# A four-layer residual kernel: the RNN moved from one to four steps behind the LSTM, with one product for the h of four tokens

### Which function is being tuned?

```python
x = x + lstm(x, cond)     # L0: z = x_t Wx + b + h Wh; c = f*c + i*g; h = o*tanh(c)
x = x + rnn(x, cond)      # L1: h = tanh(x_t Wx + b + h Wh)
x = x + moe(x, cond)      # L2: gate from means over all tokens, top 2 of 4, experts 256-1024-256 with gelu
x = x + lstm(x, cond)     # L3: as L0, other weights
```

### What does the change do?

The RNN lags four steps. At every fourth step PE multiplies the LSTM's h of four tokens in one group of eight matmuls with 64 columns; the RNN's own h is still multiplied token by token with 16. The ring of f16 h grows from two to eight tokens. Three more steps follow the recurrence in which the RNN ends alone; the products for the logits' sums and some expert products are put there. The last tokens enter the logits one by one as the RNN gives them.

```diff
--- before.py
+++ after.py
@@ -43,7 +43,9 @@
 GATE_COLUMN = (3, 1, 0, 2)
 CANDIDATE = 3
 BLOCK = 32
-RNN_LAG = 1
+
+RNN_BATCH = 4
+RNN_LAG = RNN_BATCH
 
 GROUP = 2
 
@@ -56,7 +58,7 @@
 
 ROOM_FIRST = 6
 ROOM_SECOND = 7
-ROOM_LAST = 4
+ROOM_TRAIL = 3
 MIDDLE_ROOMS = (8, 12, 7)
 WARM_PRODUCTS = 13
 H_SCALE = 256.0
@@ -118,8 +120,8 @@
         return sum(e in ACTIVE[b_] for b_ in range(c))
 
 
-    DRAIN = T
-    SECOND = T + len(MIDDLE_ROOMS) - 1
+    DRAIN = T + RNN_LAG - 1
+    SECOND = DRAIN + len(MIDDLE_ROOMS) - 1
     UNITS = SECOND + T
     L3_STEP = T - BLOCK
 
@@ -130,16 +132,16 @@
 
     def other_products(u):
         if u < DRAIN:
-            return (u % LAID == RNN_LAG) + 2 * (first_h3_at(u) is not None)
+            return (u % RNN_BATCH == 0) + (u % LAID == RNN_LAG % LAID) + 2 * (first_h3_at(u) is not None)
         slot = (u - SECOND) % BLOCK
         return 4 * (x_products_3_at(slot) is not None) + 2 * (slot == 1)
 
     def room(u):
         if DRAIN <= u <= SECOND:
             return MIDDLE_ROOMS[u - DRAIN]
-        if u == T - 1:
-            return ROOM_LAST
-        return max((ROOM_FIRST - (u % 4 == 3) if u < SECOND else ROOM_SECOND) - other_products(u), 0) if u > 0 else 0
+        if T <= u < DRAIN:
+            return ROOM_TRAIL if u > T else 0
+        return max((ROOM_FIRST if u < SECOND else ROOM_SECOND) - other_products(u), 0) if u > 0 else 0
 
 
 
@@ -321,7 +323,8 @@
         xz = sb("xz", [P, 2, HALVES, BLOCK, GATES, B])
 
         h_seq = sb("h_seq", [P, BLOCK, HALVES, B])
-        h16 = sb("h16", [P, 2, HALVES, PARTS, B], F16)
+
+        h16 = sb("h16", [P, LAID, HALVES, PARTS, B], F16)
         zs = sb("zs", [P, HALVES, GATES, B])
 
         cell = sb("cell", [P, HALVES, 1 + GATES, B])
@@ -591,7 +594,7 @@
                     if s == max(xT_unit[k], 0) + 1:
                         load_x(k + 1)
                 store_fills(s)
-                if slot == 2 and 0 < n < BLOCKS - 1:
+                if slot == RNN_LAG + 1 and 0 < n < BLOCKS - 1:
                     load_xz(n + 1)
                 if s == L3_STEP - 1:
                     sp.dma_start(wx[:], L3_Wh.rearrange("(k p) n -> p k n", p=P)).then_inc(wh3_in, 16)
@@ -625,7 +628,7 @@
             sp.wait_ge(z_ready, HALVES * z_before(T))
             load_expert(0, E)
             load_weighted(0)
-            for u in range(DRAIN, SECOND):
+            for u in range(T, SECOND):
                 store_experts(u)
             for s in range(T):
                 n, slot = divmod(s, BLOCK)
@@ -683,7 +686,7 @@
                         for gate in range(GATES):
                             c = gate_column(gate, m)
                             for a in range(PARTS):
-                                last = mm(zp[:, gate], w16[:, a, k, c:c + P], h16[:, (step - 1) % 2, k].rearrange("p a b -> p (a b)"),
+                                last = mm(zp[:, gate], w16[:, a, k, c:c + P], h16[:, (step - 1) % LAID, k].rearrange("p a b -> p (a b)"),
                                           False, k == a == 1)
                         if k == 1:
                             last.then_inc(z_ready, 1)
@@ -728,10 +731,12 @@
                 if r == 2 * HALVES - 1:
                     last.then_inc(fill_ps, 1)
 
-            def rnn_step(slot, parity, t, c):
-                if t > 0 and (slot % LAID == 0 or t == T - 1):
+            def rnn_x_parts(slot, parity, t, c):
+
+
+                if t > 0:
                     pe.wait_ge(rnn_zs_ready, t)
-                if t == T - 1:
+                if t == T - RNN_BATCH:
                     pe.wait_ge(h_ready, HALVES * T)
                 if slot % LAID == 0:
                     if slot == 0 and c == 0:
@@ -743,12 +748,19 @@
                     out_z = z1[:].rearrange("p (n a b) -> p n a b", a=PARTS, b=B)[:, 0:LAID * HALVES, 0]
                     mm(out_z, ident_z[:], rnn_xz[:, parity, slot:slot + LAID].rearrange("p t m b -> p (t m) b"),
                        True, False)
-                z = rnn_z_of(slot)
+                first = slot % LAID
+                zb = z1[:].rearrange("p (n m c) -> p n m c", m=HALVES, c=PARTS * B)[:, first:first + RNN_BATCH]
                 for k in range(HALVES):
+                    of_batch = h16[:, first:first + RNN_BATCH, k].rearrange("p t a b -> p t (a b)")
                     for m in range(HALVES):
                         for a in range(PARTS):
-                            last = mm(z[:, m].rearrange("p a b -> p (a b)"), w1_16[:, a, 0, k, m * P:(m + 1) * P],
-                                      h16[:, t % 2, k].rearrange("p a b -> p (a b)"), False, t == 0 and k == a == 1)
+                            last = mm(zb[:, :, m], w1_16[:, a, 0, k, m * P:(m + 1) * P], of_batch, False, False)
+                return last
+
+            def rnn_step(slot, parity, t, c):
+                if t % RNN_BATCH == 0:
+                    last = rnn_x_parts(slot, parity, t, c)
+                z = rnn_z_of(slot)
                 if t > 0:
                     pe.wait_ge(rnn_h_ready, t)
                     for k in range(HALVES):
@@ -918,20 +930,22 @@
                     max_row(2)
                 if s == L3_STEP + 12:
                     max_spread(2)
-                if s == T - 1:
+                if s == T:
                     pe.wait_ge(h0_copied, 1)
                     logits_of_sums()
-                if s < T:
+                    for slot in (BLOCK - 2, BLOCK - 1):
+                        for k in range(HALVES):
+                            mm(logits, h_seq[:, slot, k], span_w[:, 3, k], False, False)
+                if s >= T:
+
+                    for k in range(HALVES):
+                        mm(logits, rnn_h[:, r[1], r[0] - 1, k], span_w[:, 2, k], False, False)
+                if s < DRAIN:
                     expert_products(s)
 
-            for slot in (BLOCK - 2, BLOCK - 1):
-                for k in range(HALVES):
-                    mm(logits, h_seq[:, slot, k], span_w[:, 3, k], False, False)
             pe.wait_ge(rnn_tanh, T)
-            for slot in (BLOCK - 2, BLOCK - 1):
-                for k in range(HALVES):
-                    last = mm(logits, rnn_h[:, (BLOCKS - 1) % 2, slot, k], span_w[:, 2, k], False,
-                              slot == BLOCK - 1 and k == 1)
+            for k in range(HALVES):
+                last = mm(logits, rnn_h[:, (BLOCKS - 1) % 2, BLOCK - 1, k], span_w[:, 2, k], False, k == 1)
             last.then_inc(logits_ps, 1)
             expert_products(DRAIN)
 
@@ -1323,11 +1337,11 @@
 
                 dve.wait_ge(cell_tanh, HALVES * step + m + 1)
                 nc.vector.tensor_tensor(h_seq[:, slot, m], o_scaled[:, m], tanh_c[:, m], ALU.mult).then_inc(h_parts, 1)
-                nc.vector.tensor_tensor(h16[:, step % 2, m, 0], o_scaled[:, m], tanh_c[:, m], ALU.mult).then_inc(h_parts, 1)
+                nc.vector.tensor_tensor(h16[:, step % LAID, m, 0], o_scaled[:, m], tanh_c[:, m], ALU.mult).then_inc(h_parts, 1)
 
             def h_low(step, slot, m):
                 dve.wait_ge(h_parts, PARTS * (HALVES * step + m + 1))
-                nc.vector.tensor_tensor(h16[:, step % 2, m, 1], h_seq[:, slot, m], h16[:, step % 2, m, 0],
+                nc.vector.tensor_tensor(h16[:, step % LAID, m, 1], h_seq[:, slot, m], h16[:, step % LAID, m, 0],
                                         ALU.subtract).then_inc(h_ready, 1)
 
             def lstm_step(step, slot, rnn):
@@ -1585,9 +1599,9 @@
                                          h_seq[:, of_block.start:BLOCK - 2].rearrange("p t h b -> p (h b) t"),
                                          AX_X).then_inc(last_sums_ready, 1)
                 if s == T - 2:
-                    dve.wait_ge(rnn_tanh, LAST)
+                    dve.wait_ge(rnn_tanh, T - RNN_LAG - 1)
                     nc.vector.reduce_sum(last_sums[:, 2],
-                                         rnn_h[:, (BLOCKS - 1) % 2, of_block.start:BLOCK - 2
+                                         rnn_h[:, (BLOCKS - 1) % 2, of_block.start:BLOCK - RNN_LAG - 1
                                                ].rearrange("p t h b -> p (h b) t"),
                                          AX_X).then_inc(last_sums_ready, 1)
                 if s == T - 5:
@@ -1612,8 +1626,11 @@
                 r = rnn_at(s)
                 if lstm:
                     lstm_step(s, slot, r)
-                elif r is not None:
+                else:
                     rnn_sum(*r)
+                    if r[2] < T - 1:
+                        rnn_high(*r)
+                        rnn_low(*r)
                 if s == 0:
                     split_rnn_low()
                 prepare_gate(s)
@@ -1626,15 +1643,15 @@
                     take_fill(*fill)
                 if lstm and slot == HALF_BLOCK:
                     start_x1(n, 0)
-                if lstm and slot == HALF_BLOCK + 1:
+                if lstm and slot == HALF_BLOCK + RNN_LAG:
                     end_x1(n, 0)
-                if lstm and slot == HALF_BLOCK + 2:
```

(5 more changed lines are left out.)

### What did one profiled run look like?

The page is one execution under the profiler, slowest core; times in us unless marked ns, Lnnn a source line. Parts: engine busy times, 40 slices in busy tenths (PEclk is TensorE's granted clock), DMA queues, the critical chain, the costliest instruction groups (busy, mean ns, idle before and its releaser), DMA issues.

```text
span 1358.8 us, 59691 instructions
## 1 busy us (share of the span) xinstructions
PE 1266.3 (93%) x23987; PEld 1122.5 (83%) x23987; DVE 1117.7 (82%) x8298; ACT 723.4 (53%) x2866; POOL 0.4 (0%) x5
## 2 busy tenths in 40 slices
PE   9999999999999999999999999999999999986443
PEld 8778789999999999999888888888888888875432
DVE  5798888888888888888887878888787888878775
ACT  4555555556555555565536555555555555553442
POOL 0000000000000000000000000000000000000000
PEclk8898999999999999999999999999999999996555
DMA  5353111010100101001021010010101001010000
GB/s 165 103 196 142 65 66 48 11 49 11 50 11 19 50 11 50 11 11 42 11 72 49 10 49 25 14 45 10 57 10 49 25 13 54 10 64 2 10 2 9
DMA packets 28609, 57.88 MB, mean 43 GB/s; under 512 B 3160, under 2 KB 12972, under 8 KB 27564
## 3 DMA queue, kind: packets, MB, share of 16 engines
q1 hardware_dynamic: 28180, 54.03, 11.7%
q10 hardware_dynamic: 152, 0.04, 0.0%
HBM read 34.67 MB, written 19.40 MB: 40 GB/s over the span
## 4 chain that ended last, share of the span: by engine, by line
PE 82%; DVE 15%; ACT 2%; issue 1%; DVEq 0%; POOLq 0%
PE z_half L648 30%; PE down L648 20%; PE up L648 20%; PE z_rnn L648 8%; PE bulk L648 3%; DVE prod L1308 2%; DVE cell L1314 2%; ACT cell L1018 2%; DVE h L1330 2%; DVE zs L1302 2%; DVE h_seq L1325 2%; DVE o_scaled L1319 1%; DVE h L1326 1%; DVE rnn_zs L1358 0%; DVE y L1384 0%
## 5 line engine op out<-in xcount | busy, mean ns | idle before, releaser
L648 PEld LDWEIGHTS z_half<-h,wh 128*128 128x128 f16 x16320 | 458.2, 97 | 169.5 <-DVE h L1330 143.1
L648 PE MATMUL z_half<-h,wh 128*128 128x16 f16 x16320 | 490.8, 170 | 81.7 <-DVE h L1330 79.9
L1018 ACT ACTIVATE cell<-zs 128x32 f32<-128x32 f32 x1020 | 215.1, 230 | 398.2 <-DVE zs L1302 397.7
L648 PE MATMUL up<-x,up_w 128*128 128x256 f32 (+1 forms) x1352 | 317.1, 360 | 0.0
L648 PE MATMUL down<-hid,down_w 128*128 128x256 f32 (+1 forms) x1346 | 316.0, 360 | 0.0
L1302 DVE TENSOR_REDUCE zs<-z_half 128x32 f32<-128x64 f32 x1020 | 211.4, 224 | 125.0 <-PE z_half L648 118.1
L1045 ACT ACTIVATE tanh_c<-cell 128x8 f32<-128x8 f32 x1024 | 214.7, 210 | 168.1 <-DVE cell L1314 128.3
L648 PEld LDWEIGHTS up<-x,up_w 128*128 128x128 f32 x1352 | 230.0, 191 | 21.2
L648 PEld LDWEIGHTS down<-hid,down_w 128*128 128x128 f32 x1346 | 228.2, 190 | 20.7
L1308 DVE SCALAR_TENSOR_TENSOR prod<-cell 128x16 f32<-128x16 f32 x1024 | 176.0, 172 | 54.6 <-ACT cell L1018 9.1
L1330 DVE TENSOR_TENSOR h<-h_seq,h 128x8 f16<-128x8 f32 x1024 | 170.5, 166 | 26.7
(11 more groups left out here) (187 smaller groups left out, 725.3 us busy)
## 6 DMA issues: line engine op xcount, KB each, us to landing
expert_out<-y SPq DMA_DIRECT2D x36, 256.0 KB, 2.0
wh<-expert_out SPq DMA_DIRECT2D x28, 256.0 KB, 5.7
x_products<-y SPq DMA_DIRECT2D x12, 512.0 KB, 3.0
xz<-x_products SPq DMA_DIRECT2D x6, 1024.0 KB, 5.0
up_w<-in_L_cond_ew_dram SPq DMA_DIRECT2D x4, 1024.0 KB, 7.9
down_w<-in_L_cond_ew_dram SPq DMA_DIRECT2D x4, 1024.0 KB, 9.7
x_rows<-in_x_dram SPq DMA_DIRECT2D x16, 128.0 KB
wx<-in_L_cond_Wx_dram SPq DMA_DIRECT2D x2, 1024.0 KB, 7.4
```

The source lines that it names most:

```text
L648: return nc.tensor.matmul(out_ap, lhsT, rhs, start=start, stop=stop, skip_group_check=True)
L1018: nc.scalar.activation(cell[:, m, 1:1 + GATES].rearrange("p g b -> p (g b)"), zs[:, m].rearrange("p g b -> p (g b)"), ACT.Tanh, scale=gate ...
```

### What were the times without the change?

| | |
|---|---|
| time, median of 3 runs | 1365.37 us (1361.14 to 1368.66) |
| time of the profiled execution | 1360.92 us |
| its span | 1358.8 us |
| PE busy | 1266.3 us (93%) |
| PE weight load busy | 1122.5 us (83%) |
| DVE busy | 1117.7 us (82%) |
| ACT busy | 723.4 us (53%) |
| chain that ended last | PE 82%, DVE 15%, ACT 2% |

### What was expected?

The prediction took the first pass to be bound by the order of work on PE. Savings of 32 us, less 6 us lost and 2 us net for the trail, gave 24 us: 1341 us, range 1329 to 1355.

### What happened to the run time?

Faster: a run takes 1.2% less time than it did.

| | before | after |
|---|---|---|
| time, median | 1366.88 us (4 runs, 1361.14 to 1368.66) | 1349.88 us (4 runs, 1345.74 to 1351.10) |
| ratio | | 0.9877, 95% interval 0.9839 to 0.9916 |
| time of the profiled execution | 1360.92 us | 1351.10 us |
| its span | 1358.8 us | 1349.0 us |
| PE busy | 1266.3 us | 1247.0 us |

The kernel is 17.0 us faster by the medians, 1.2%. The spans of the two traced executions lie only 9.8 us apart: that of before was faster than all four timed runs, that of after is the slowest of its four.

What follows compares the result with a forecast made beforehand.

Steps and rivals of the forecast that it cites:

- PE as the bound of the first pass: First pass: PE busy 99.94 of 100 us, a step being 2.60 us of PE products with no pause.
- the floor: First-pass recurrence: 1.53 us from sum to h, about 2.3 us with the products ahead; 6 us counted lost, including DVE-bound steps.
- The price of a wide product: RNN's products with the LSTM's h, every fourth step: eight 64-column products take 0.25 to 0.35 us, saving 32 us over 256.
- The trail: After the recurrence: three trailing RNN steps cost 4 us; logits' products and eight expert slots moved there give 2 us back.
- The sum: Whole kernel: 32 us saved, less 6 us lost and 2 us net for trailing steps, gives 24 us.

### Why was the prediction right in direction, and too high in size?

**Main cause, shown.** The kernel gets faster, by 17.0 us of the medians, because the RNN's products with the LSTM's h take less of PE, which set most steps of the first pass: 512 wide products stand in the place of 2048 narrow ones. Its first pass fell from 670.4 to 652.4 us. With the lag and the trail but all the narrow products in place, the kernel took 1363.8 us, no faster than before (1361.1 us on that chip), and its first pass 667.1 us.

**PE as the bound of the first pass: right, but only as far as the loop lets it.** The prediction read a step as 0.79 + 0.40 + 1.41 = 2.60 us of PE's work without a pause. That held for three steps of four. After the change PE has 2.39 us in a common step, and the step takes 2.47.

**The step that was off: the floor.** The prediction put the recurrence's own loop, from one h to the next, at about 2.3 us and took 6 us off for it. It is 2.47 us, as a run with no wide product after the first four tokens shows it: 0.79 us from the first product of z_half to the sum, 1.62 us from the sum to the first half's f16 h, and 0.06 us to the next product. The estimate took 1.53 us for the second part from a step in which DVE came late to the sum, because it had other work. The chain counts the sum there only from the end of that work, 0.16 us ahead of the gates, though the sum had started 0.08 us earlier; where the sum waits for PE, the gates follow 0.26 us after its start. The 0.06 us to the next product were left out. The right number stood in the trace of before. The steps that have one expert slot less, every fourth, have 0.79 + 0.40 + 1.19 = 2.38 us of PE's work, as in this chain of the kernel before:

```profile
508.77 0.79 PE z_half L648 x32
509.55 0.40 PE z_rnn L648 x16
509.96 1.19 PE up L648 x6
```

Yet they took a median of 2.471 us from h to h, and the steps of the second pass that have expert products 2.474 us. The mean of steps 64 to 223 could so fall only from 2.586 to 2.497 us. Two runs show that this is a floor. Without those wide products the steps stay at 2.489 us; with DVE's subtraction for the low part of h taken out of the loop, and PE's products as many and as wide, they fall to 2.419 us and the whole to 1299.9 us.

**The price of a wide product: bound right, estimate a little high.** Predicted were 0.25 to 0.35 us for a group of eight wide products. They start 29 ns apart, against 25 ns with 16 columns (medians of the trace after, 200 to 600 us), so 0.23 us. The Trainium skill, in "TensorE: Matmul & The Clock Gate", section "Wait — 56ns, not 53.3ns?", says that starts never come closer than about 25 ns however few the columns, and otherwise, at the full clock, at the columns over 2.4 GHz plus about 2.5 ns, which is an estimate of 29 ns for 64; this trace agrees with both. PE's saving was thus larger than predicted, (0.80 - 0.23) / 4 = 0.14 us a step or 36 us over 256, and the first pass gained 18.1: half of it was lost to the floor and to steps that DVE held already. The last 32 steps, in which DVE also splits the second LSTM's weights, took 2.66 us before and 2.67 after.

**The trail: too cheap by 7.5 us.** Predicted were 4 us for the three trailing RNN steps, less 2 us for work moved into them; the middle, from the last h of the first pass to the first of the second, took 26.9 us and not 17.5, 9.5 us more. With the logits' sums back in the last step of the recurrence and expert products in their place, the granted clock stayed at 1.00 and the middle was 21.6 us, 4.1 us over before: about 1.4 us for each trailing step. The other 5.4 us, by difference, go with the half clock. In the changed kernel the clock is 0.50 for 13.7 us from the third trailing step on, after PE had run mostly products of 4 and 16 columns; four expert products then take 2.00 us and eight 3.41, not 1.73. Three other traces with the same trail fit in between: 23.4 to 23.9 us of middle with 6.8 us at half clock. What brings the clock down, the narrow products or the short pause of PE ahead of them, stays open.

**The sum: in part luck.** Predicted were 32 - 6 - 2 = 24 us. In the two traces the first pass gains 18.1 us, of which 4.0 us lie in the first 63 steps, where the clock differed too. The middle loses 9.5 and the second pass 0.5, and with 1.8 us gained at the start and 0.1 us lost at the end the sum is 9.8 us, less than half of the forecast. The medians give 17.0 us, with an interval of about 11 to 22, so that they came nearer to the 24 owes more to the spread of single executions than to the terms. Single executions of the kernel before differ by up to 16 us on one chip (1354.0 to 1370.4 us), and that goes with the granted clock: its mean over the span is 0.949 in the shortest of these 21 runs and 0.931 in the longest. At the same mean clock (0.937, 0.939 and 0.942) three of the four runs of the kernel after took 1351.0, 1348.8 and 1345.7 us, 12 to 15 us less than runs of the kernel before among these 21. What sets the clock apart from run to run stays open.

### What carries over to other kernels?

Before work is taken off a busy engine, find the shortest steps of the same loop in the trace of before: they can show the floor of the recurrence, and the gain ends there. Here they took 2.471 us with 2.38 us of PE's work. A dependent loop is timed in a step in which each link waits for the one ahead, not in one in which an engine came late. And lag added for the sake of batching is paid at the end, here with 9.5 us, in a tail of narrow work in which the engine's clock may fall and slow what comes behind.

### What did the runs show of the hardware?

An f16 matmul of 64 columns costs 29 ns of PE in a row of such, one of 16 columns 25 ns, each with weights of its own: four times the columns for 16% more time.

PE can read as fully busy and still not set the pace: in the kernel after it reads 99.74 of 100 us from 460 to 560 us. A shorter loop outside PE, with PE's products as many and as wide, took the kernel to 1299.9 us, against 1346.4 us on the same chip for the loop as it was and less work on PE. The Trainium skill, in "Perfetto Trace Analysis", section "Identifying the Most-Contended Engine", says that the busy share of matmuls is no good measure of how close a kernel is to the roofline, since they are pipelined, and names the weight loads' busy share among what to use instead. This trace agrees so far as the weight loads show the pause: from 60 to 690 us their idle time ahead of z_half rose from 46.5 to 70.5 us, that of the matmuls only from 8.9 to 13.6.

The clock fell to 0.50 although PE read 4.00 of 4.00 us busy in the 4 us in which that happened, mostly with narrow products; in the 4 us before, it had read 3.50. It stayed at 0.50 until 697.3 us, though from 685.2 us on PE worked without a pause, mostly on expert products.
